# Moving the attention mask of the first graph network from TensorE to GpSimd

## The edit

For the first network, the mask bank is kept as 0 or -2^100 (a second VectorE instruction scales the 0/1 comparison), TensorE's mask matmul is dropped, and GpSimd adds the mask to the kink `rl` in SBUF. The maxima wait for that add through the semaphore `row_ok`, and stand behind the residual of stage k-1 in VectorE's order. The second network keeps its mask matmul.

```diff
--- before.py
+++ after.py
@@ -308,6 +308,8 @@
         sj_ps = sem("sj_ps")
         kcol_ok = sem("kcol_ok")
         kink_ok = sem("kink_ok")
+        mask_raw = sem("mask_raw")
+        row_ok = sem("row_ok")
         max_ok = sem("max_ok")
         probs = sem("probs")
         pt_ps = sem("pt_ps")
@@ -505,10 +507,13 @@
             def score_rows(cols, mask, done, bank=psT):
 
                 for b in range(GB):
-                    pe.matmul(bank[:, b * P:(b + 1) * P], cols[:, b:b + 1].broadcast_to((P, P)), ident[:],
-                              start=(b == 0), stop=False, is_transpose=True, skip_group_check=True)
-                pe.matmul(bank[:], big_eye[:], mask[:].rearrange("p b j -> p (b j)"), start=False, stop=True,
-                          skip_group_check=True).then_inc(done, 1)
+                    last = pe.matmul(bank[:, b * P:(b + 1) * P], cols[:, b:b + 1].broadcast_to((P, P)), ident[:],
+                                     start=(b == 0), stop=(mask is None and b == GB - 1), is_transpose=True,
+                                     skip_group_check=True)
+                if mask is not None:
+                    last = pe.matmul(bank[:], big_eye[:], mask[:].rearrange("p b j -> p (b j)"), start=False, stop=True,
+                                     skip_group_check=True)
+                last.then_inc(done, 1)
 
             def turn_probs(src, done, bank=psT):
                 for b in range(GB):
@@ -607,10 +612,8 @@
                             pe.wait_ge(l_max, group(it, q, 1, 1))
                         if phase == 0 and has_group(it, q - 1):
                             pe.wait_ge(l_pt_ok, group(it, q - 1, 1, 1))
-                        if layer(k + 2) == 0:
-                            pe.wait_ge(mask0_ok, group(it, (k + 2) // PER * SLOTS + (k + 2) % PER, 1, 1))
                         pe.wait_ge(score_cols, stage(it, k + 2, 2, 1))
-                        score_rows(scol[(k + 2) % SLOTS], mask0[(k + 2) % SLOTS], sj_ps)
+                        score_rows(scol[(k + 2) % SLOTS], None, sj_ps)
                     if step in (3, 5) and phase == 0 and has_group(it, q - 1):
                         half = int(step == 5)
                         if half == 0:
@@ -1030,7 +1033,10 @@
                         else:
                             dve.wait_ge(adj_in, landed(it, g))
                         dve.tensor_tensor(mask0[g % SLOTS][:], first_adj[g] if first(it, k + 2) else adjin[:], neg_eye[:].rearrange("p (a j) -> p a j", a=1)
-                                          .broadcast_to((P, GB, P)), ALU.is_le).then_inc(mask0_ok, 1)
+                                          .broadcast_to((P, GB, P)), ALU.is_le).then_inc(mask_raw, 1)
+                        dve.wait_ge(mask_raw, group(it, g, 1, 1))
+                        dve.tensor_scalar(mask0[g % SLOTS][:], mask0[g % SLOTS][:], -BIG, None,
+                                          ALU.mult).then_inc(mask0_ok, 1)
                     if step == 0 and l1 and phase == 2:
                         dve.wait_ge(l_kink, group(it, q, 1, 1))
                         scores_and_max(lrl, lv, lnmax).then_inc(l_max, 1)
@@ -1044,13 +1050,13 @@
                         mean_var(st1, mv1).then_inc(y_ok, 1)
                     if step == 1 and l1 and phase == 1:
                         second_half(it, k, q, 0)
+                    if step == 2 and has(it, k - 1):
+                        residual(it, k - 1)
                     if step == 2 and has(it, k + 2):
-                        dve.wait_ge(kink_ok, stage(it, k + 2, 1, 1))
+                        dve.wait_ge(row_ok, stage(it, k + 2, 1, 1))
                         scores_and_max(rl, vv, nmax).then_inc(max_ok, 1)
                         if first(it, k) and k == -2:
                             low_w1(0)
-                    if step == 2 and has(it, k - 1):
-                        residual(it, k - 1)
                     if step == 2 and has(it, k + 1):
                         if has(it, k):
                             dve.wait_ge(rb_ok, stage(it, k, 2, 1))
@@ -1294,6 +1300,11 @@
                     pool.tensor_tensor(ln1[:, 0, :], mv1[:, :, 1], eps_sq[:], ALU.add).then_inc(ln1_small, 1)
                     pool.wait_ge(ln1_small, stage(it, k + 1, 2, 1))
                     pool.tensor_tensor(ln1[:, 1, :], ln1[:, 0, :], mhalf[:], ALU.pow).then_inc(ln1_small, 1)
+                if has(it, k + 2):
+                    pool.wait_ge(kink_ok, stage(it, k + 2, 1, 1))
+                    if layer(k + 2) == 0:
+                        pool.wait_ge(mask0_ok, group(it, (k + 2) // PER * SLOTS + (k + 2) % PER, 1, 1))
+                    pool.tensor_tensor(rl[:], rl[:], mask0[(k + 2) % SLOTS][:], ALU.add).then_inc(row_ok, 1)
                 if has(it, k - 2) and layer(k - 2) < L - 1:
                     s = (k - 2) % SLOTS
                     pool.wait_ge(x_ok, stage(it, k - 2, 2, 1))
```

## The computation

```python
mask = adjacency_matrix.astype(jnp.float32) + jnp.eye(n) > 0
for l in range(3):
    si = x @ attn_w[l, :d]; sj = x @ attn_w[l, d:]
    scores = si[:, :, None] + sj[:, None, :] + attn_b[l]
    scores = jnp.where(scores >= 0, scores, 0.2 * scores)
    scores = jnp.where(mask, scores, -jnp.inf)
    attn = jax.nn.softmax(scores, axis=-1)
    agg = jnp.einsum('bij,bjd->bid', attn, x)
    h = layernorm(x + agg, g1[l], beta1[l])
    ff = gelu(h @ W1[l] + b1[l]) @ W2[l] + b2[l]
    x = layernorm(h + ff, g2[l], beta2[l])
```

## The kernel as it stood

| | |
|---|---|
| time, median of 3 runs | 2466.08 us (2465.97 to 2467.18) |
| the profiled execution's own time, and its span | 2467.64 us, 2465.8 us |
| TensorE busy | 2400.0 us, 97% |
| VectorE busy | 2013.9 us, 82% |
| ScalarE busy | 2025.9 us, 82% |
| GpSimd busy | 1674.1 us, 68% |
| TensorE's share of the chain that ended last | 82% |
| mean of a GpSimd 128x1024 f32 tensor_tensor (L1325) | 2.36 us |
| VectorE's wait for the kink before the maxima | 64.4 us, 88 times |

### Profiler output for the unedited kernel

One profiled execution on the slowest core, in us unless ns is written; L12 is line 12 of the kernel. 1 busy time (PEld: TensorE's weight loads), 2 busy tenths in 40 slices (PEclk: granted clock), 3 DMA queues, 4 the chain that ended last, 5 costly groups with the idle time before them and its releaser, 6 DMA issues.

```text
span 2465.8 us, 48330 instructions
## 1 busy us (share of the span) xinstructions
PE 2400.0 (97%) x16104; PEld 1695.9 (69%) x16104; DVE 2013.9 (82%) x7199; ACT 2025.9 (82%) x4205; POOL 1674.1 (68%) x1610
## 2 busy tenths in 40 slices
PE   5999999999999999999999999999999999999995
PEld 3666767777677767777677776777767776677764
DVE  6777888788878888878887789878888878888867
ACT  4868788888887888788888788878897879887876
POOL 3546676668776787666866678766785768765774
PEclk9999999999999999999999999999999999999997
DMA  6111221113211232112311132212221113211211
GB/s 194 27 35 40 69 56 23 39 44 82 57 39 23 53 86 52 31 39 57 82 35 40 31 78 69 40 27 57 68 67 25 39 44 82 57 35 27 50 43 63
DMA packets 299385, 129.89 MB, mean 53 GB/s; under 512 B 211072, under 2 KB 297856, under 8 KB 299136
## 3 DMA queue, kind: packets, MB, share of 16 engines
q1 hardware_dynamic: 294640, 122.21, 21.0%
q10 hardware_dynamic: 4496, 4.60, 0.6%
HBM read 59.66 MB, written 16.78 MB: 31 GB/s over the span
## 4 chain that ended last, share of the span: by engine, by line
PE 82%; DVE 6%; ACT 6%; POOL 4%; issue 1%; DMA 0%; ACTq 0%; DVEq 0%; POOLq 0%; SPq 0%
PE psY L558 35%; PE psH L542 30%; PE psG L521 6%; PE psG L542 4%; PE psT L515 2%; PE psT L508 2%; PE psG L623 1%; PE psT L623 1%; ACT psH L753 1%; PE psT L510 1%; ACT ghi L753 1%; ACT rr L731 1%; ACT xs L731 1%; POOL rb L1325 1%; POOL xs L1300 1%
## 5 line engine op out<-in xcount | busy, mean ns | idle before, releaser
L558 PE MATMUL psY<-w2h,ghi 128*128 128x256 f16 x3072 | 838.0, 273 | 8.3 <-DVE rr L953 4.4
L558 PE MATMUL psY<-w2l,ghi 128*128 128x256 f16 x3072 | 837.9, 273 | 0.0
L558 PE MATMUL psY<-w2h,glo 128*128 128x256 f16 x3072 | 837.9, 273 | 0.0
L753 ACT ACTIVATE ghi<-psH,b1col 128x512 f16<-128x512 f32 x672 | 463.9, 690 | 312.4 <-PE psH L542 308.8
L943 DVE TENSOR_TENSOR glo<-psH,ghi 128x512 f16<-128x512 f32 x672 | 458.6, 684 | 253.7 <-ACT psH L753 253.6
L542 PE MATMUL psH<-hth,w1h 128*128 128x512 f16 x1344 | 510.4, 380 | 6.1 <-DMA htl<-nhl 5.9
L542 PE MATMUL psH<-htl,w1h 128*128 128x512 f16 x1344 | 510.3, 380 | 0.0
L542 PE MATMUL psH<-hth,w1l 128*128 128x512 f16 x1344 | 510.1, 380 | 0.0
L753 ACT ACTIVATE psH<-psH,b1col 128x512 f32<-128x512 f32 x672 | 444.9, 662 | 0.0
L558 PEld LDWEIGHTS psY<-w2h,ghi 128*128 128x128 f16 x3072 | 300.7, 98 | 105.0 <-DVE glo L943 8.2
L558 PEld LDWEIGHTS psY<-w2l,ghi 128*128 128x128 f16 x3072 | 300.8, 98 | 94.4
(11 more groups left out here) (190 smaller groups left out, 4716.5 us busy)
## 6 DMA issues: line engine op xcount, KB each, us to landing
x<-in_x_dram SPq DMA_DIRECT2D x32, 512.0 KB, 4.9
out_dram<-ob SPq DMA_DIRECT2D x30, 512.0 KB, 2.9
xin<-in_x_dram SPq DMA_DIRECT2D x28, 512.0 KB, 3.6
adj<-in_adj_dram SPq DMA_DIRECT2D x31, 256.0 KB, 3.3
adjin<-in_adj_dram SPq DMA_DIRECT2D x30, 256.0 KB, 4.0
xs<-in_x_dram SPq DMA_DIRECT2D x4, 512.0 KB, 10.5
x<-in_L_gnn_W_dram SPq DMA_DIRECT2D x4, 512.0 KB, 7.4
hth<-nhl SPq DMA_TRANSPOSE x96, 3.2
```

Source lines behind the costliest of these rows:

```text
L558: last = pe.matmul(psY[b // 2][:, b % 2 * D:(b % 2 + 1) * D], g[:, c, b * P:(b + 1) * P], w[:, l, c, :], start=(c == 0 and n == 0 and b % ...
L753: last = act.activation(dst, bank[:], ACT.Gelu, bias=b1col[:, layer(k), m:m + 1], scale=1.0 / WSCALE)
```

## A guess before measuring

TensorE, busy 97%, was taken as the bound; 64 stages at +0.2 and 32 at +0.6 us make +32 us, less up to 4 us of waits and some absorbed delay: +26 us, so 2492 us, range 2458 to 2516.

## Measured

The edit cost 4.6% of the run time.

| | before | after |
|---|---|---|
| time, median | 2466.02 us (4 runs) | 2578.26 us (2577.24 to 2579.48, 4 runs) |
| ratio | | 1.0456, 95% interval 1.0441 to 1.0470 |
| the profiled execution's own time, and its span | 2467.64, 2465.8 us | 2577.9, 2576.1 us |
| TensorE busy | 97% | 93% |
| TensorE's share of the chain that ended last | 82% | 48% |

The changed kernel is 112 us slower, more than four times the loss that was forecast and far outside its range. The page of the changed kernel: the span, the busy shares, the granted clock, the chain that ended last, and three groups (busy us, mean ns | idle before them and what ended it).

A forecast was written before the change was run, and what follows sets the result against it.

The forecast's parts named there:

- The first step: TensorE, every stage: one matmul of 512 columns less, 0.22 us, 21 us over 96 if nothing else moves.
- The second step: GpSimd, between kink and maxima: the added 128x512 mask add takes 1.2 us, half of 2.36 us for 128x1024.
- The third step: Stage of the kind without a mask: exponentials' table load 0.9 to 1.0 us later, net loss 0.4 to 0.5 us.
- the 4 us of waits: Residual on VectorE, now earlier: it gives back up to 4 us of waits in the sum.
- The fourth step: Stages where GpSimd's power ends after the kink: shift 1.5 us, margin over 1 us, net loss 0.3 us.
- The fifth step: The 32 mask-building stages: later GpSimd delays the maxima past TensorE's write of the bank, about 0.8 us; summed at +0.6.
- The rival: Add nearer 0.7 us: later gelu still meets TensorE's need, matmuls pure gain, about 2450 us; chance of faster 0.18.

## Looking back

### Why the prediction was wrong: a longer chain that two delays share

The forecast was 2492 us, 26 us slower than before; the kernel took 2578.3 us, 112 us slower. A stage is one layer of the first network for four graphs, and phases 0, 1 and 2 are the three kinds of window over which the second network's work is spread. 32 of the 96 windows also build a mask.

**Main cause.** Every stage has a chain from the scores on TensorE over kink, maxima, exponentials (with a table load) and gelu to the low half of the fourth gelu, which TensorE needs again. The change makes that chain 1.3 to 2.3 us longer, while it takes only 0.22 us of work from TensorE. The table load starts 4.93 to 5.75 us after the scores instead of 3.41 to 4.43 us, and waits 180.2 us in all for the maxima. The margin was about 0.4 us in phase 1, so TensorE stands: 77.3 us for low halves and 21.0 us for the bank of the scores. The mean stage grew by 1.17 us, 112 us in 96 stages.

**Two delays, each enough.** The maxima wait for whichever ends later, the GpSimd add or the residual now in front of them. With the maxima put back in front of the residual and the add kept, the kernel took 2575.7 us; with the add left out and the new order kept, 2606.0 us; with both undone (and the scores unmasked), 2450.3 us. Neither repair alone helps. Without the add the residual still holds the maxima; with the maxima in front, the residual comes late instead and TensorE waits 65.6 us for its PSUM banks. The 2606.0 us have a third cost in them, VectorE instructions that stood behind a GpSimd addition; with such collisions taken away, the new order alone cost the kernel before 78 us (2544.0 us). The shares of the two can't be added up, and a single-cause story would have been false either way.

**The first step: 0.22 us saved per stage, about 21 us.** About right: without add and without the new order the kernel was 16 us faster than before.

**The second step: an add of 1.2 us.** Right: 1.16 us in every stage.

**The third step: the maxima follow the add, so the table load comes 0.9 to 1.0 us later in a phase 1 stage without a mask.** This is the step that failed. It took the residual for harmless. But VectorE works in order, and the residual can't start before TensorE has finished the second product of the stage before: it started 2.7 us after the scores, ended 4.0 us after them, and the add was ready at 3.0 us. The load came 1.53 us later. Less the margin of 0.39 us, which was read correctly, that makes a loss of 1.14 us; it was 1.10 us, and the forecast 0.4 to 0.5 us. With the maxima in front of the residual the load came only 0.84 us later, about as the step said, but the stage still lost 1.07 us, since the late residual made TensorE wait by itself. So the step had no place for the residual in either order. For phase 0 stages without a mask the same step said a gain of 0.15 us, and they lost 0.46 us, with TensorE standing 0.41 us for the bank of the scores. The exchange of two instructions was in the diff; it was counted only for the 4 us of waits that it might remove.

**The fourth step: phase 2 loses 0.3 us, since the table load comes 1.5 us later and the margin is over 1 us.** The delay was right (1.52 us) and the stall that it makes on TensorE is 0.43 us, but the stage lost 1.38 us. In 12 of 18 such stages a further 0.87 us of stall came from VectorE's subtraction, which ran into a GpSimd addition that it used to precede: 3.20 us instead of 1.2 us. In the other six TensorE waited 1.2 us for the transposed probabilities, 0.7 us more than before. With GpSimd made to wait for the subtraction, the stall of 0.87 us went, and the kernel took 2571.6 us, 6.7 us less.

**The fifth step: mask windows lose 0.6 us.** The step followed a phase 0 window, where GpSimd's power comes first and the add after it. There the mechanism was right: TensorE stood 1.24 us on average for the bank of the scores. But the loss was 1.26 us. In phase 1, which has about a quarter of the mask windows, the add held the maxima too, but TensorE stood at another place: 2.55 us for the low half of the fourth gelu, where it had stood 0.57 us in all before, and the loss was 1.93 us (0.3 us of that mean is one stage at a lower granted clock). In phase 2 the table load came no later than without a mask, and the loss was 1.75 us.

Taken together, the 64 stages without a mask were put at 0.2 us each and lost about 1.0 us, and the 32 with one were put at 0.6 us and lost about 1.6 us, by the means of each kind of stage and how often it comes.

**The rival, faster if the add took 0.7 us,** did not arise.

The Trainium skill, page "SBUF — State Buffer", section "Who interferes with whom", says that a VectorE instruction with two SBUF inputs contends with a GpSimd instruction that reads SBUF, and that the one that comes second stands still for the whole of the other. The traces agree in both directions: VectorE second took 3.20 us instead of 1.2 us (and 2.55 instead of 0.42 us for a column score), GpSimd second took 3.27 us instead of 2.35 us in the kernel before, where it cost nothing.

### What to carry to other kernels

When work leaves a bound engine for another, compare what it saves per stage with what it adds to the latency of the loop that returns to that engine; here 0.22 us against 1.5 us, with 0.4 us of margin in a phase 1 stage. Read every exchange of two instructions in an in-order queue as a new dependency: what does the one in front wait for, and who waits for the one behind? When two delays end in one place, undo them together as well as one by one, or each looks harmless; and look again at which instruction comes first wherever an instruction of one engine can hold up another engine's, since a small delay can turn that round.

### What the runs showed of the hardware

- VectorE's subtraction and its column score, both with two inputs in SBUF, did not run beside a GpSimd addition: the later one stood until the earlier one had ended. The subtraction took 3.20 us instead of 1.2 us when it came 0.24 us second, and the addition 3.27 us instead of 2.35 us when it came 0.19 us second.
- Leaving an instruction out can cost time: without the 1.16 us add, GpSimd's later addition came early enough to block a column score in phase 1 (2.55 us instead of 0.42 us), and the kernel became 28 us slower.
- TensorE's granted clock stayed at 1.00 through stalls of about 1.1 us. Behind six stalls of 2.55 us in the changed kernel it stayed at 1.00 five times and fell to 0.59 over 4 us once, and that stage took 1.7 us longer. Behind a stall of 3.25 us, in the kernel with the new order alone, it was 0.50 (1.2 GHz) for 4 us. With such a stall in every phase 1 stage between 400 and 2200 us the mean clock of that kernel was 0.969; with the stalls cut to 1.1 us it was 0.992.
- A table load of ScalarE in front of the exponentials waits for the data too: it started only when the maxima were there, 94 times in the changed kernel, so its 1.28 us came on top of the wait.
